# The last tile's second shared step moved behind the sorted blocks, the slot inversion one step earlier, and the last layer's first tile prepared inside the attention's row of steps

### Which function is being tuned?

```python
# B, twice
for j in range(2):
    gate = xf @ router_W[j] + router_b[j]
    _, ids = top_k(gate + gate_bias[j], 2)              # 2 of 6 experts
    weights = softmax(where(sel, gate, -inf))
    h = xf @ exp_Wup[e] + exp_bup[e]
    h = silu(h @ exp_Wg[e] + exp_bg[e]) * h             # per expert e
    combined = sum_e weights_e * (h @ exp_Wdown[e] + exp_bdown[e])
    s = (xf @ share_Wup + share_bup).reshape(-1, 2, I)  # two shared experts
    s = silu(s @ share_Wg + share_bg) * s
    share_out = (s @ share_Wdown + share_bdown).sum(axis=1)
    y = xf + combined + share_out
    xf = y * rsqrt(mean(y * y) + EPS) * norm_w[j]
x = x + gb * xf
# C: x = x + ga * attention(layernorm(x) * (1 + ca) + sa)
# D
h = layernorm(x) * (1 + cb) + sb
t = h * rsqrt(mean(h * h) + EPS) * norm_weight          # routed, top 2 of 8
x = x + gb * (h + experts(t))
```

### Which lines change?

The last old step of a round is placed behind the 21 sorted steps (LATE = 1), with the second shared expert's weights loaded and rounded once more and its rows read back late into a slot of `got`. The sorted steps, their gathers and the inversion (INVERT_AT = 8, steps 8 to 11) each come one step earlier; in step 8 the first one-hot build stands ahead of the gated product. The fetches of the first two tiles wait only for the scatters, the third also for the late step's transposes. D's statistics of tiles 0 and 1 and D's modulation of tile 0 are put into VectorE's step 8 of stage C; the other engines no longer wait for all of C before D, except TensorE's logits of tile 0. Buffers of the closing fetches lie elsewhere. Cut to its core:

```diff
 NQ, NGD = max(NQB, NQD), -(-NBD // GROUP)
-STEPS, LB, WM = 2 * NB + NBB, 2 + NBB, KD * D
+LATE = 1
+FRONT_STEPS, LATE_LOAD = 2 * NB - LATE, 2 + NBB
+STEPS, LB, WM = 2 * NB + NBB, 3 + NBB, KD * D
 OUTS = STEPS - NB
-ROUTE_AT, COUNT_AT, INVERT_AT, GATES_AT = NB - 2, NB - 1, NB + 1, NB + 5
+ROUTE_AT, COUNT_AT, INVERT_AT, GATES_AT = NB - 2, NB - 1, NB, NB + 5
 COLS = PICKS * NT
 RAWS = 4
...
         self.rnd, self.first, self.count = rnd, rnd * STEPS, STEPS
-        order = [("new", t) for t in range(NB)] + [("old", t) for t in range(NB)] + [("sort", k) for k in range(NBB)]
+        order = [("new", t) for t in range(NB)] + [("old", t) for t in range(NB - LATE)]
+        order += [("sort", k) for k in range(NBB)] + [("old", t) for t in range(NB - LATE, NB)]
         self.steps, users = [], {}
         for j, (kind, n) in enumerate(order):
-            load = {"new": 0, "old": 1}.get(kind, 2 + n)
+            load = {"new": 0, "old": 1 if j < FRONT_STEPS else LATE_LOAD}.get(kind, 2 + n)
             i = self.first + j
             self.steps.append(Step(i, kind, rnd * (NBB if kind == "sort" else NB) + n, rnd * LB + load, load not in users, users.get(load - 2)))
             users[load] = self.steps[-1]
 
     def at(self, j):
         return self.steps[j] if 0 <= j < self.count else None
+
+
+def row_slot(t, rnd):
+
+    return t % 4 if t < NB - LATE else (rnd * NBB + NBB + t - (NB - LATE)) % 4
 
 
...
             sp.wait_ge(r.wu_lo.sem, r.wu_lo.at(previous))
         if i >= 2 and n < 2 + RAWS:
-            sp.wait_ge(r.joined.sem, r.joined.at(rnd * NB + NB - 1))
-        if n >= 2:
+            sp.wait_ge(r.joined.sem, r.joined.at(rnd * NB + NB - LATE - 1))
+        if 2 <= n < LATE_LOAD:
             expert[n] = bass.ds(sp.value_load(b.expert_i[0:1, n - 2:n - 1], min_val=NS, max_val=U0 - 1), 1)
         sp.dma_start(b.w_raw[i][:, 0:WM], d["units0"][expert[n], :, 0:WM].squeeze(0)).then_inc(r.loaded[i].sem, 16)
...
             sp.wait_ge(r.scattered[i].sem, r.scattered[i].at(uses_of(NBB, SENDS, i) - 1))
         for t in range(BACKS):
+            if t == BACKS - 1:
+                sp.wait_ge(r.gT_ps.sem, r.gT_ps.at(STEPS - 1))
             fetch_sync(sp, b, r, dram.kept[0], t)
     for t in range(NB):
...
         sp.wait_ge(r.row_kept[par].sem, r.row_kept[par].at(rnd * (NB // 2) + NB // 2 - 1))
     if rnd == 0:
         sp.wait_ge(r.fold_kept.sem, r.fold_kept.at(0))
-    for t in range(NB):
+    for t in range(NB - LATE):
         if t >= 4:
             sp.wait_ge(r.gT_ps.sem, r.gT_ps.at(rnd * STEPS + NB + t - 4))
         elif rnd == 1:
@@ -1110,15 +1121,19 @@
             first_mats(n)
         if n >= 3:
             last_mat(n - 1)
-            biases(n - 1)
+            if n - 1 < LATE_LOAD:
+                biases(n - 1)
+    for t in range(NB - LATE, NB):
+        sp.wait_ge(r.gT_ps.sem, r.gT_ps.at(first_sort(rnd * NBB + NBB - 4 + t - (NB - LATE))))
+        sp.dma_start(b.got[:, row_slot(t, rnd), :, :], rows_of(dram.rows[rnd], t)).then_inc(r.reloaded[t % 4].sem, 16)
 
 
 def first_sort(kg):
-    return (kg // NBB) * STEPS + 2 * NB + kg % NBB
+    return (kg // NBB) * STEPS + FRONT_STEPS + kg % NBB
 
 
 def sort_out(kg):
-    return (kg // NBB) * OUTS + NB + kg % NBB
+    return (kg // NBB) * OUTS + NB - LATE + kg % NBB
 
 
...
         elif st.kind == "old":
             t = st.n % NB
             pe.wait_ge(r.reloaded[t % 4].sem, r.reloaded[t % 4].at(rnd * 2 + t // 4))
-            src = lambda c, f: b.got[:, t % 4, c, f * P:(f + 1) * P]
+            src = lambda c, f: b.got[:, row_slot(t, rnd), c, f * P:(f + 1) * P]
         else:
             pe.wait_ge(r.gathered[st.slot].sem, r.gathered[st.slot].at(st.turn))
...
         elif st.before is not None:
             act.wait_ge(done.sem, done.at(index(st.before)))
         elif st.load >= 2:
-            act.wait_ge(done.sem, done.at(rnd * (OUTS if done is r.down_ps else STEPS) - 1))
+            ended = LATE if st.load % LB == 0 else 0
+            act.wait_ge(done.sem, done.at(rnd * (OUTS if done is r.down_ps else STEPS) - 1 - ended))
         act.activation(b.w_hi_flat[st.load % 2][:, lo:hi], b.w_raw[i][:, lo:hi], ACT.Copy).then_inc(sig.sem, 1)
 
...
                 weigh_scalar(act, b, r, 0, 3)
         if rnd == 1 and j < 1:
             square_scalar(act, b, r, 0, j + 3)
-        if INVERT_AT <= j < INVERT_AT + 4:
+        if INVERT_AT < j < INVERT_AT + 4:
             hot_part(j - INVERT_AT)
         if third is not None and third.fresh:
             gate_weights(third)
@@ -1392,6 +1408,8 @@
             taken(third)
             if third.fresh:
                 up_weights(third)
+        if j == INVERT_AT:
+            hot_part(0)
         if after is not None:
             if after.out is not None:
...
                 up_weights(third)
         if j == COUNT_AT + 1:
             places_vector(v, b, link, r)
+            hot_vector(v, b, r, rnd, 0)
         if rnd == 0:
             near(j + 3)
         if after is not None:
@@ -1607,8 +1626,6 @@
             picked_vector(v, b, link, r, rnd)
         if j == COUNT_AT:
             ranks_vector(v, b, link, r, rnd)
-        if j == COUNT_AT + 1:
-            hot_vector(v, b, r, rnd, 0)
         if j == GATES_AT:
             gates_vector(v, b, s, link, ("B0", "B1")[rnd])
...
         if k >= 4:
             g.wait_ge(r.gT_ps.sem, r.gT_ps.at(first_sort(kg - 4)))
         else:
-            g.wait_ge(r.gT_ps.sem, r.gT_ps.at(rnd * STEPS + 2 * NB - 1))
+            g.wait_ge(r.gT_ps.sem, r.gT_ps.at(rnd * STEPS + FRONT_STEPS - 1))
         for c in range(QB):
             q = k * QB + c
...
 
     old_rows(0)
+    sp.wait_ge(r.o.sem, r.o.at(2 * OUTS - 1))
     sp.dma_start(b.heads, d["consts"][:, 1, :]).then_inc(s.load_c_small.sem, 16)
     sp.dma_start(b.c_bo, d["bo_rows"]).then_inc(s.load_c_small.sem, 16)
...
         if j == -1:
             gate_output()
+        if j == NB:
+            d_stats_vector(v, after, q, 0)
         if is_tile(j - 1):
             divide(j - 1)
+        if j == NB:
+            d_modulate_vector(v, after, q, 0)
         if is_tile(j - 2):
             project(j - 2)
+        if j == NB:
+            d_stats_vector(v, after, q, 1)
         if is_tile(j):
             soft(j, 0)
...
 
 
+def d_stats_vector(v, b, r, t):
+    par = t % 2
+    for c in range(CT):
+        v.bn_stats(b.p_stats[par][:, c, :], tile_of(b, t, c)).then_inc(r.stats.sem, 1)
+    v.wait_ge(r.stats.sem, r.stats.at(t))
+    absorb(v, b, par)
+    for c in range(CT):
+        v.bn_aggr(b.p_mv[par][:, c, :], b.p_stats[par][:, c, :]).then_inc(r.mv.sem, 1)
+
+
+def d_modulate_vector(v, b, r, t):
+    par = t % 2
+    if t >= 2:
+        v.wait_ge(r.hn.sem, r.hn.at(t - 2))
+        v.wait_ge(r.hT_ps.sem, r.hT_ps.at(t - 2))
+    v.wait_ge(r.rs.sem, r.rs.at(t))
+    h = b.p_h[par]
+    for c in range(CT):
+        v.scalar_tensor_tensor(h[:, c, :], tile_of(b, t, c), b.p_mv[par][:, c, 0:1], b.mod[:, CB, :], ALU.subtract, ALU.mult).then_inc(r.xn.sem, 1)
+    for c in range(CT):
+        v.wait_ge(r.xn.sem, r.xn.at(t, c + 1))
+        v.scalar_tensor_tensor(h[:, c, :], h[:, c, :], b.p_rs[par][:, c:c + 1], b.mod[:, SB, :], ALU.mult, ALU.add).then_inc(r.h.sem, 1)
...
             xt = b.x[:, (t * CT + 2 * i) * D:(t * CT + 2 * i + 2) * D]
             v.tensor_tensor(xt, xt, b.bank[6 + i][:, :], ALU.add).then_inc(r.xh.sem, 1)
 
-    stats(0)
     for k in range(KD):
         v.tensor_tensor(b.p_diag[:, k, :], b.ident, b.mod[:, GB, k * P:(k + 1) * P], ALU.mult).then_inc(r.diag.sem, 1)
-    for t in range(NB):
-        modulate(t)
+    for t in range(1, NB):
+        d_modulate_vector(v, b, r, t)
         if t + 1 < NB:
-            stats(t + 1)
-        if t >= 1:
-            residual(t - 1)
-            logits(t - 1)
+            d_stats_vector(v, b, r, t + 1)
+        residual(t - 1)
+        logits(t - 1)
     logits(NB - 1)
     residual(NB - 1)
...
 
 
-def d_prep_tensor(pe, b, r):
+def d_prep_tensor(pe, b, r, m):
     pe.wait_ge(r.router.sem, r.router.at(0))
-    pe.wait_ge(r.diag.sem, r.diag.at(0))
     for t in range(NB):
...
             ins.then_inc(r.hT_ps.sem, 1)
         pe.wait_ge(r.hT.sem, r.hT.at(t))
+        if t == 0:
+            pe.wait_ge(m.x.sem, m.x.at(NB - 1))
         for c in range(CT):
             for k in range(KD):
                 ins = pe.matmul(b.bank[4 + par][:, c * E1:(c + 1) * E1], b.p_hT[par][:, k, c * P:(c + 1) * P], b.router["D"][:, k, :],
@@ -2238,6 +2262,8 @@
         ins.then_inc(r.logit_ps.sem, 1)
         if t >= 1:
             pe.wait_ge(r.xh.sem, r.xh.at(t - 1))
+        else:
+            pe.wait_ge(r.diag.sem, r.diag.at(0))
         for c in range(CT):
             for k in range(KD):
...
                 b.sent_both = sb(over, "sent", [P, 2, QB, D])
                 b.sent = [b.sent_both[:, i, :, :] for i in range(2)]
-                b.back = [b.got[:, 2 * i:2 * i + 2, :, :] for i in range(2)] + [b.sent_both]
```

(27 more changed lines are left out.)

### What does the profiler show before the change?

One profiled execution on the slowest core, in us unless ns is written; L12 is line 12 of the kernel. 1 busy time (PEld: TensorE's weight loads), 2 busy tenths in 40 slices (PEclk: granted clock), 3 DMA queues, 4 the chain that ended last, 5 costly groups with the idle time before them and its releaser, 6 DMA issues. The chain is left out here.

```text
span 2034.6 us, 31786 instructions
## 1 busy us (share of the span) xinstructions
PE 1766.5 (87%) x11154; PEld 1559.6 (77%) x11154; DVE 1402.5 (69%) x2513; ACT 1029.3 (51%) x2078; POOL 821.1 (40%) x868
## 2 busy tenths in 40 slices
PE   5899999999978999999949999996499883899990
PEld 4788888888877878888838788886266683899990
DVE  4665556546433888777756987775798687688886
ACT  4344334434412344555546355553688353788882
POOL 2132232323211114777721157776221030788840
PEclk8899999999998899999969999998699966899995
DMA  4100000000023131666553226664600013688857
GB/s 155 62 1 11 10 10 0 10 10 0 10 88 103 55 105 40 202 192 202 168 190 122 91 78 199 203 186 146 221 32 1 1 63 114 206 278 277 257 193 258
DMA packets 146216, 231.43 MB, mean 114 GB/s; under 512 B 28082, under 2 KB 103092, under 8 KB 141108
## 3 DMA queue, kind: packets, MB, share of 16 engines
q1 hardware_dynamic: 122484, 165.47, 24.6%
q0 software_dynamic: 23616, 64.52, 10.5%
HBM read 174.07 MB, written 55.33 MB: 113 GB/s over the span
## 5 line engine op out<-in xcount | busy, mean ns | idle before, releaser
L178 POOL TENSOR_TENSOR spare_g<-neg_half 128x1 f32<-128x1 f32 x80 | 20.7, 259 | 622.2 <-ACT a_sg L538 142.5
L167 PE MATMUL bank<-gT_hi,w_hi 128*128 128x512 f32 x592 | 246.0, 416 | 2.4 <-DVE gT_lo L1526 2.4
L167 PE MATMUL bank<-gT_hi,w_lo 128*128 128x512 f32 x592 | 237.3, 401 | 0.0
L167 PE MATMUL bank<-gT_lo,w_hi 128*128 128x512 f32 x592 | 236.2, 399 | 0.0
L1731 POOL DMA_INDIRECT got<-b_rows,b_gather_i x168 | 171.9, 1023 | 65.1 <-issue 50.6
L1526 DVE TENSOR_TENSOR gT_lo<-bank,gT_hi 128x512 fp32r<-128x512 f32 x148 | 97.0, 689 | 132.4 <-ACT gT_hi L1334 99.1
L1364 ACT ACTIVATE m_hi<-gs 128x512 fp32r<-128x512 f32 x116 | 73.0, 633 | 128.3 <-DVE gs L1533 69.0
L167 PEld LDWEIGHTS bank<-gT_hi,w_lo 128*128 128x128 f32 x592 | 113.2, 191 | 27.6
L167 PE MATMUL bank<-w_hi,m_hi 128*128 128x256 f32 x464 | 130.5, 281 | 2.8 <-DVE shared L1555 1.4
L167 PEld LDWEIGHTS bank<-gT_hi,w_hi 128*128 128x128 f32 x592 | 113.6, 192 | 22.9 <-DVE gT_lo L1526 2.5
L167 PEld LDWEIGHTS bank<-gT_lo,w_hi 128*128 128x128 f32 x592 | 113.9, 192 | 21.5
(11 more groups left out here) (455 smaller groups left out, 5731.2 us busy)
## 6 DMA issues: line engine op xcount, KB each, us to landing
v_raw<-in_units SPq DMA_DIRECT2D x39, 1024.0 KB, 5.0
w_raw<-in_units SPq DMA_DIRECT2D x52, 256.0 KB, 4.9
shared<-in_units SPq DMA_DIRECT2D x40, 256.0 KB, 4.4
b_rows<-x SPq DMA_DIRECT2D x16, 512.0 KB, 2.9
got<-b_rows SPq DMA_DIRECT2D x16, 512.0 KB, 3.9
close_back<-b_kept SPq DMA_DIRECT2D x16, 512.0 KB, 7.8
d_back<-d_kept SPq DMA_DIRECT2D x16, 512.0 KB, 8.5
w_raw<-b_folded SPq DMA_DIRECT2D x24, 256.0 KB
```

The costliest lines, as they stand in the source:

```text
L167: ins = pe.matmul(out, a, b, start=first and n == 0, stop=last and n == of - 1)
L178: eng.tensor_tensor(b.spare_g[:, i:i + 1], b.neg_half[:, 0:1], b.neg_half[:, 0:1], ALU.mult)
```

### What were the times without the change?

| | us |
|---|---|
| median of 3 runs (lowest, highest) | 2039.94 (2038.27, 2041.88) |
| profiled execution: time, span | 2036.51, 2034.6 |
| PE busy | 1766.5 (87%) |
| DVE busy | 1402.5 (69%) |
| ACT busy | 1029.3 (51%) |
| POOL busy | 821.1 (40%) |
| PE busy in 1340 to 1400 us, sorted steps of round 1 | 60.0 of 60.0 |
| period of one sorted step there | 9.3 |

### Faster or slower?

Faster: a run takes 0.81% less time than it did.

| | before | after |
|---|---|---|
| median us (lowest to highest) | 2039.87 (2038.27 to 2041.88, 4 runs) | 2022.23 (2020.49 to 2025.15, 4 runs) |
| profiled execution: time, span | 2036.51, 2034.6 | 2022.72, 2020.9 |
| PE, DVE, ACT, POOL busy us | 1766.5, 1402.5, 1029.3, 821.1 | 1766.8, 1408.0, 1031.1, 820.8 |
| mean granted clock of TensorE | 0.927 | 0.931 |

The ratio is 0.9919 (95% interval 0.9907 to 0.9931): 17.6 us less by the medians. The two profiled executions lie 13.8 us apart; the one of before was faster than any of the four timed ones, so sums from the traces come out some 4 us too small. No engine has less to do; waits went.

The account below looks back on a forecast made before the run. TensorE was taken as saturated in the rounds except for waits for data in the stretches touched. Terms 11 - 2 + 8 = 17 us, from 2039.9 to 2023 us, 2014 to 2032 us in 8 of 10 cases.

Parts of the forecast that it names:

- TensorE's 7.8 us nearly vanish: 8 us: Start of the last layer's preparation: TensorE's wait for the first modulated tile nearly goes, 8 us won.
- tile 0's work would fit into C's tail: End of stage C: VectorE idles there, so the first tile's 5 us of work fit in.
- 5.5 us, once per round, 11 us together: End of each round: with the late shared step the last scatters start earlier, from 1407.5; 11 us won in all.
- TensorE may lose 1 us a round: Step 8: VectorE's one-hot builds and first sum stand ahead of the product; 2 us lost in both rounds.
- the delay didn't repeat: Inversion steps after step 8: VectorE has about 1 us free in each, so the delay should not recur.
- the way to the slower side that I had named: Eight inversion steps stall about 4 us each: 32 us lost against 17 won, near 2055 us; slower by over 0.2%: 0.03.

### Why was the prediction right, and where its terms were wrong?

The forecast was 2023 us (2014 to 2032), and the kernel took 2022.2. The sum was right by luck, because two errors cancelled: it had 9 us for the two rounds (two times 5.5 for the last scatters, less 2 for the earlier inversion) and 8 for the last layer, where the parts run alone gave 2.1 and 14.1 us.

**The main cause: tile 0 of the last layer is modulated inside the attention's row.** With the last layer's part alone the kernel took 2024.0 us against 2038.1, 14.1 us less; with the rounds' part alone 2036.0, 2.1 us less; the whole change, by its ratio of 0.9919, 16.5 us less at that base. Within the last layer's part the modulation is what counts. With the statistics of tiles 0 and 1 moved and the modulation left behind C, the kernel won about 3 us (ratio 0.9985, 0.4 to 5.7 us), though only 3.3 us of work had gone back. That kernel, too, had the closing buffers moved and the engines' waits for all of C dropped, so these are not the gain.

**"TensorE's 7.8 us nearly vanish: 8 us" was mis-sized.** The mechanism was right, the wait did vanish; the term measured 14.1 us by the medians (12.8 by the ratio) and 12.2 and 13.4 in two traces. I priced the wait and forgot what the wait does. Behind it TensorE ran at granted clock 0.50: tile 0's transposes, logit and residual products took 1.95, 3.58 and 3.61 us, where at full clock they take 1.04, 1.95 and 2.03, some 4 us less. The wait and these 4 us make 12, near the 11.1 us by which tile 0's logits came earlier, and that is most of the 12.2. The rest is in the pace: before, VectorE waited 1 us in each tile for a residual product, and the first seven tiles' logits followed each other 7.1 to 7.3 us apart; with tile 0 ready, five tiles came every 6.7 to 6.8 us. Only in the first 10 us was the clock another (1.00 for 0.50); behind them it was 0.7 to 0.9 in both kernels. The last logits stood 80.2 us behind C's last softplus step before, 66.8 with the last layer's part alone, and still 77.4 (1689.42 - 1612.06) with the modulation left behind, where TensorE waited 4.4 us and its first products took 3.58 and 3.61 us again. No run kept the wait and held the clock up, so the split between wait and clock is read from the traces. That tile 0's work would fit into C's tail was right: C's last addition came no later.

**"5.5 us, once per round, 11 us together" for the late shared step** missed an order on VectorE. The last block's scatters were to leave ahead of TensorE's end, from an empty queue of GpSimd, and they did: GpSimd had been idle for 4.49 us. But in the last sorted step VectorE rounds the late step's product and a weight matrix (1.16 and 0.68 us) before it empties the sorted block: TensorE's last matmul of that block's down product began at 1406.57 and took 0.28 us, the scatters began at 1409.56. With that order turned round, the first of them came 1.7 us earlier at the end of round 1, counted from the round's first gather, and the last 1.3 us earlier in both rounds; TensorE's wait before the late step's down product grew from 2.6 to 5.3 us, and the time (ratio 0.9912 against 0.9919) does not tell the two apart.

**"TensorE may lose 1 us a round" for the earlier inversion was wrong by a factor of four.** I had looked at the one-hot build ahead of the product and at 1 us of free time in the later steps. Step 8 also turns the ranks into places (3 us), which no later step does. From the rounding of the rows just before step 8's work to the same rounding five steps later, VectorE takes 56.4 us before (1138.41 to 1194.77) and 60.6 us after (1136.12 to 1196.75). These 4.3 us arise in step 8, whose interval grew from 14.3 to 19.3 us; 0.7 us is given back later. TensorE shows it as a wait of 3.9 us for GpSimd. Whether GpSimd's product or VectorE's full row sets it was not settled: halving the product took 1.5 us off the wait, 1 to 2 us off the way to the first gather and 2.4 us off the time, within the noise. As forecast, the delay didn't repeat in the following steps, two of which last 11.3 us as before; the way to the slower side that I had named, 4 us lost in each of them, did not come.

Net of that price the forecast had 4.5 us a round; from the ranks of the routing (step 7) to the last scatter a round gained 2.8 and 1.1 us. The two misses, 1.3 to 1.8 us for the order and 3.3 for the price, are more than what is short, by some 1 to 3 us a round; what the late step gave beyond the forecast is not shown by a run of its own.

**The earlier inversion had to be paid, though.** With the inversion back in steps 9 to 12 TensorE waited 8.3 us a round for gathered rows and then lost 2.5 us to the lower clock (0.80 in the 10 us behind the wait); that kernel took 2034.1 us, about 12.5 us more than the change. The late step moves the first gather's deadline up by a step, so the two go together, and together they are worth the 2.1 us that the rounds' part alone showed.

### What carries over to other kernels?

Price a wait of TensorE with what follows it: here 7.8 us of idle time cost 12 to 14, because the next products ran at half the clock (some 4 us) and held back the engine that feeds the next tiles; the first small piece of the next stage, made early in another engine's idle time, took the wait away. Before work is pulled into a step, add up that step's whole list on the engine, not the slack of its neighbours. When a step is moved to cover a transfer, look at what every engine does between the last product and the transfer's issue, for an in-order engine may put the moved step's work ahead of it.

### What was unexpected in the hardware?

GpSimd's product of 1344 elements a partition took 4.42 us, that of 672 (the other half given to ScalarE) took 3.29: 1.13 us for half, so by estimate 2.26 us of work and 2.16 us of something else. In both kernels it began about 0.2 us behind the start of VectorE's one-hot build of 2.29 us, whose two inputs lie in SBUF. And in the change one of VectorE's sums of two SBUF tensors took 1.605 us instead of 0.68, once a round, where it began at 1145.65 and GpSimd's product ended at 1146.71; with the product halved, ending at 1145.10, all 32 of them took 0.68 to 0.69. Each engine seems to wait until the other's instruction is over. The Trainium skill, "SBUF — State Buffer", section "SBUF: two separate sides", says the same: VectorE and GpSimd share a port pair that one instruction holds to its end, and a VectorE operation with two SBUF inputs takes part in it against a GpSimd operation that reads SBUF. The numbers agree with that; no run here separated it from other causes.
